# Softmax row sums in windowed attention: five GpSimd adds a step instead of six, and two tiles instead of one summed by TensorE

## What was changed

One constant is lowered. GpSimd then adds tiles 0 to 5 of a step (five additions of two halves instead of six), and the loop of the `rowsum` filler over `range(ADDS + 1, KEYS)` runs over tiles 6 and 7 instead of tile 7 alone. The waits that count `summed`, and the choice between `summed` and `tail_used` for the reuse of a buffer, follow from the same constant.

```diff
 SLOTS = STEPS * KEYS
-ADDS = KEYS - 2
+ADDS = KEYS - 3
 LEAD = 3
```

## The program it belongs to

```python
qkv = jnp.einsum('balc,adc->bald', xa, W_in) + b_in[None, :, None, :]
q, k, v = jnp.split(qkv, 3, axis=-1)
...
scores = jnp.einsum('balhd,bamhd->bahlm', q * scale, k)
attn = jax.nn.softmax(scores, axis=-1)
o = jnp.einsum('bahlm,bamhd->balhd', attn, v).reshape(b, A, L, c)
o = jnp.einsum('balc,adc->bald', o, W_out) + b_out[None, :, None, :]
y = o + xa
mu = jnp.mean(y, axis=-1, keepdims=True)
var = jnp.mean((y - mu) ** 2, axis=-1, keepdims=True)
y = (y - mu) * jax.lax.rsqrt(var + EPS) * gamma + beta
```

## The kernel as it stood

| what | value |
|---|---|
| time, median of 3 runs | 4304.29 us (4301.78 to 4307.34) |
| the profiled execution: its own time, its span | 4305.46 us, 4303.6 us |
| TensorE matmuls busy | 4157.5 us, 97% |
| GpSimd busy | 3672.2 us, 85% |
| VectorE busy | 3262.8 us, 76% |
| ScalarE busy | 2710.2 us, 63% |
| mean granted TensorE clock | 0.988 |
| chain that ended last, by engine | PE 70%; DVE 16%; issue 5%; ACT 5%; POOL 2% |

### Its profile

One profiled execution on the slowest core, in us unless ns is written; L12 is line 12 of the kernel. 1 busy time (PEld: TensorE's weight loads), 2 busy tenths in 40 slices (PEclk: granted clock), 3 DMA queues, 4 the chain that ended last, 5 costly groups with the idle time before them and its releaser, 6 DMA issues.

```text
span 4303.6 us, 62248 instructions
## 1 busy us (share of the span) xinstructions
PE 4157.5 (97%) x23200; PEld 2370.6 (55%) x23200; DVE 3262.8 (76%) x3333; ACT 2710.2 (63%) x4899; POOL 3672.2 (85%) x1609
## 2 busy tenths in 40 slices
PE   7999999999999999999999999999999999999996
PEld 5555555555555555555555555555555555555552
DVE  6777777777777777777777777777787777777772
ACT  3666666666666666666666666666666666666663
POOL 3988888888889888888888898888888888988885
PEclk8999999999999999999999999999999999999997
DMA  5324323333233243233332332432433323323321
GB/s 165 79 70 99 66 74 94 83 81 94 64 92 94 70 99 70 70 94 90 88 85 63 88 94 70 99 70 70 109 78 88 88 60 86 94 70 98 70 60 40
DMA packets 173196, 356.56 MB, mean 83 GB/s; under 512 B 32992, under 2 KB 72032, under 8 KB 172896
## 3 DMA queue, kind: packets, MB, share of 16 engines
q1 hardware_dynamic: 172896, 352.58, 33.2%
HBM read 77.21 MB, written 38.27 MB: 27 GB/s over the span
## 4 chain that ended last, share of the span: by engine, by line
PE 70%; DVE 16%; issue 5%; ACT 5%; POOL 2%; DMA 1%; SPq 0%; POOLq 0%; ACTq 0%
PE ps_s L658 19%; PE ps_m L673 18%; PE ps_o L686 17%; DVE row_neg L627 7%; PE ps_x L749 7%; PE ps_x L730 5%; ACT probs L504 5%; POOL sums L425 2%; DVE y L611 2%; DVE y L608 2%; DVE x_lo L603 1%; DVE parts L541 1%; PE ps_x L738 1%; PE ps_x L760 1%; DVE inv_sum L572 1%
## 5 line engine op out<-in xcount | busy, mean ns | idle before, releaser
L425 POOL TENSOR_TENSOR sums<-sums,probs 128x1024 f32<-128x1024 f32 x1280 | 3005.7, 2387 | 5.2 <-ACT probs L504 5.2
L504 ACT ACTIVATE probs<-ps_s 128x512 f32<-128x512 f32 x4096 | 2291.8, 598 | 1101.5 <-PE ps_s L658 1092.6
L627 DVE TENSOR_REDUCE row_neg<-ps_m 128x1 f32<-128x1024 f32 x2048 | 2432.8, 1213 | 606.5 <-PE ps_m L673 603.1
L658 PE MATMUL ps_s<-q_stack,k_stack 98*128 98x512 f32 x4096 | 1567.9, 438 | 26.9 <-ACT probs L504 14.8
L673 PE MATMUL ps_m<-k_stack,q_stack 96*128 96x512 f32 x4096 | 1150.9, 399 | 17.1 <-DVE row_neg L627 10.4
L425 POOL TENSOR_TENSOR sums<-probs 128x1024 f32<-128x1024 f32 x256 | 607.2, 2391 | 584.7 <-ACT probs L504 584.7
L658 PEld LDWEIGHTS ps_s<-q_stack,k_stack 98*128 98x128 f32 x4096 | 738.0, 189 | 623.9 <-ACT probs L504 321.8
L686 PE MATMUL ps_o<-probs,v 128*32 128x512 f32 x8192 | 989.1, 601 | 0.0
L673 PEld LDWEIGHTS ps_m<-k_stack,q_stack 96*128 96x128 f32 x4096 | 768.0, 190 | 222.5 <-DVE row_neg L627 68.0
L686 PEld LDWEIGHTS ps_o<-probs,v 128*32 128x32 f32 x8192 | 214.2, 109 | 452.4 <-issue 429.6
L730 PE MATMUL ps_x<-attn,wo 128*128 128x512 f32 x512 | 261.4, 613 | 3.5 <-DVE attn L576 2.7
(11 more groups left out here) (88 smaller groups left out, 2164.3 us busy)
## 6 DMA issues: line engine op xcount, KB each, us to landing
q_stack<-parts SPq DMA_DIRECT2D x256, 256.0 KB, 4.1
k_stack<-parts SPq DMA_DIRECT2D x256, 256.0 KB, 4.4
scratch<-in_x SPq DMA_DIRECT2D x32, 1024.0 KB, 7.1
q_stack<-parts SPq DMA_DIRECT2D x256, 128.0 KB, 4.5
k_stack<-parts SPq DMA_DIRECT2D x256, 128.0 KB, 4.0
y<-in_x SPq DMA_DIRECT2D x32, 1024.0 KB, 4.9
scratch<-stat_q SPq DMA_DIRECT2D x256, 128.0 KB, 2.7
out_y<-y SPq DMA_DIRECT2D x32, 1024.0 KB, 4.2
```

Source lines behind the costliest of these rows:

```text
L425: pool.tensor_tensor(acc, first, probs[:, u % PRING, cols], ALU.add).then_inc(summed, 1)
L504: act.activation(probs[:, u % PRING, j * HALF:(j + 1) * HALF], ps_s[:, j % 2, :], ACT.Exp, scale=SCALE).then_inc(exp_done, 1)
L627: dve.tensor_reduce(row_neg[:, step % 2, c:c + 1], ps_m[:, c % 2, :], mybir.AxisListType.X, ALU.max, negate=True).then_inc(chunk_maxed, 1)
L658: pe.matmul(ps_s[:, j % 2, :], k_stack[0:ROWS, s // 2, j, t * P:(t + 1) * P], q_stack[0:ROWS, s // 2, s % 2, j, :], start=True, stop=True) ...
```

## Timing with the edit

New time over old: 1.004, so close to no change.

| what | before | changed |
|---|---|---|
| time, median | 4306.59 us (4301.78 to 4307.34) | 4322.48 us (4320.24 to 4324.9) |
| ratio to before, 95% interval | | 1.004 [1.0026, 1.0055] |
| profiled execution: its time, its span | 4305.46, 4303.6 us | 4322.48, 4320.7 us |
| TensorE matmuls busy | 4157.5 us | 4234.8 us |
| GpSimd busy | 3672.2 us | 3073.2 us |

A forecast was written before the change was run, and what follows sets the result against it. The prediction took TensorE, 97% busy, to bound the kernel. 4304 + 110 - 58 = 4356 us, less a few us for VectorE and ScalarE slack, gave 4353 us, 1.1% slower, between 4330 and 4374 us.

The forecast's parts named there:

- +110 us for a second product with the ones: TensorE's row sums: a second tile's product costs 0.86 us a step, 110 us over 128 steps.
- -58 us for TensorE's waits for GpSimd's sums: Ahead of the product of `sums`: finishing 4.8 us earlier removes all TensorE's waits there, about 58 us.
- a few us: VectorE and ScalarE: a little more slack behind a longer filler, taking the sum from 4356 to 4353 us.
- Nothing hides it: TensorE's row sums: the second tile's 0.86 us is unhidden, as the values' products ahead are already done by TensorE.
- What counts is TensorE's wait: GpSimd: two dropped additions, 4.8 us a step, are worth nothing as busy time; only TensorE's wait before `sums` counts.

## Afterwards

### Why the prediction was wrong

The prediction said slower, 4353 us in a range of 4330 to 4374; measured were 4322.48 us against 4306.59, slower by 16 us. Its sum had three terms: +110 us for a second product with the ones in each of 128 row sums, -58 us for TensorE's waits for GpSimd's sums, which were to vanish, and "a few us" off for slack on VectorE and ScalarE. The first two were right in size: the busy time of these products rose from 133.3 to 243.8 us, and waits of 58.6 us (from start to start) are gone. What failed is the third: it was 34 us. It was small because the prediction held that nothing hides the second product and that GpSimd's length counts only by TensorE's own wait for its sums; neither is quite so.

The main cause of the outcome: TensorE's new product costs 92 us of its 110, and GpSimd's two dropped additions return 76 us instead of 58. Both were measured apart. With the fewer additions alone, and one tile left out of the denominator, the kernel took 4230.4 us; with the second product as well it takes 4322.5 us.

Below, the steps 0 to 3 are the four of each of the 32 (image, area) pairs, and a step's stretch is the time from the start of its row sum (the products with the ones) to the start of the next. A step has eight slots, in each of which TensorE makes four scores.

**"Nothing hides it", of the second product.** Right in steps 0 and 2, wrong in step 3, and in part in step 1. With the fewer additions in place the second product added 27.8 and 28.0 us to the stretches of steps 0 and 2, 21.7 us to those of step 1 and 11.6 us to those of step 3, where it is 27.5 us of work in each. With GpSimd unchanged and the product doubled, step 3 paid 6.3 us; with it left out in step 3 of the changed kernel, the kernel took 10.8 us less.

Two waits hide it in step 3. In 27 of the 32 pairs VectorE is late behind that row sum: it makes the low parts of the next image (2 x 1.22 us) before it comes to the row sums and the maxima, and TensorE, which had been ahead, waited for a maximum later in the same slot. About half of the 0.86 us lies in that wait: from before to changed these stretches grew by 0.41 us each. In three pairs, one ahead of each new area, TensorE waited there for a DMA, the load of the area's `bqk`: 13.2 us in all before, 8.6 us changed. These stretches became 3.1 us shorter in spite of the product. In step 1 most of the hidden part lies at the third score behind the row sum, where ScalarE was late: 0.16 of 0.18 us in the pair that was compared.

**"What counts is TensorE's wait" for GpSimd's sums.** Right in step 2, where the fewer additions alone brought 10.6 us and the waits were 10.0. In step 1 that the wait came back as time was luck, for a second path from GpSimd to TensorE ended just behind the first, and the change happened to shorten that too. VectorE's rescaling of `y` did not get on while GpSimd's last addition ran (mean 2.98 us instead of 1.22 for the first of the two); ScalarE, waiting for it with its affine, gave the exponentials late; and TensorE's third score waited for these. In the pair that was looked at, this held TensorE 0.34 us beyond the wait for the sums: the maxima ahead of that score began at 2105.30 us and take 0.93 us up to their successor, which began at 2106.57.

When GpSimd was kept busy just as long with additions whose result nobody uses, on the changed kernel, the time rose from 4322.5 to 4359.1 us and step 1's stretches to 1054 us, against 1051 before the change and 1017.5 with it, though TensorE never waited for the sums. So without the free rescaling the vanished wait would have brought nothing in step 1.

Of the 34 us that the products and the waits leave open, 14.6 lie in step 1: 8.8 came with the fewer additions, 5.8 are product that was hidden. The other 20.0 lie in step 3: 12.1 in the 27 pairs, 5.6 in the three and 2.3 behind the last row sum of all. Some 4 of these 20 came with the fewer additions: 2 in the 27 pairs (0.08 us each; what brought them was not tried) and 2 behind the last row sum.

The trace had it: rescalings of one shape and one engine with 1.21 and up to 4.6 us beside each other, 137 us in which ScalarE waited for that `y`, and 16% of the chain of waits on VectorE. The page of the changed kernel has 1% there and 92% on TensorE. The Trainium skill, page "SBUF — State Buffer", section "SBUF: two separate sides", says that VectorE and GpSimd share a pair of ports, and that of a VectorE operation with two SBUF inputs and a GpSimd operation that reads SBUF the one that starts first holds it for its whole length. The traces agree: the rescaling, which started while GpSimd's addition ran, ended 1.08 us after that addition before the change, and 1.08 to 1.09 us after it when the late additions were made shorter, though it had then started 1.1 us nearer to their end.

The granted clock has a small part in the difference. Between 120 and 4200 us it was at half only behind the three waits for `bqk`, 20.4 us in the kernel before and 13.6 us in the changed one; 6.8 us fewer at half speed are worth at most 3.4 us (an estimate), and they lie in the 5.6 us of the three pairs. Behind the last row sum the first half-clock stretch was 10.2 us before and 3.4 us changed, and the two groups of output products there took 3.75 and 3.78 us, then 3.38 and 1.98. These are single executions, and the stretches differ from trace to trace (0 to 6.8 us behind the waits for `bqk`), so how much of this the change brings every time is open.

### What to carry to other kernels

Price work that is moved onto the bound engine slot by slot, not by its sum: where TensorE later waits for another engine or for a DMA, the work is partly free (here about half of it in 27 of 32 pairs of one step, and all of it where a load was late), elsewhere it is paid in full. And when an engine's load shrinks, look for all that it releases, not just for the wait with its name on it: here one operation with two very different durations in the trace was the sign of a second path. Of two waits that end together, removing only the one brought nothing: with the additions kept long but TensorE's wait gone, step 1 was as slow as before.

### What the runs showed of the hardware

- A VectorE `tensor_tensor` on two SBUF inputs (128x1024, 1.22 us alone) took 2.98 us on the mean as the first of two rescalings in the kernel before, where it met a GpSimd addition in 31 of 32 pairs, and the trace shows the whole stretch as VectorE's busy time; GpSimd's addition kept its 2.39 us.
- A GpSimd addition of 128x1024 whose two inputs are the same addresses took 1.89 us, with different inputs 2.38 us (medians of 64).
- With GpSimd's late additions and one product, TensorE stood idle for 1.8 to 1.9 us between dense matmuls in step 1; in 24 of 30 pairs 3.4 us or more at a granted clock of 0.50, the 1.2 GHz level, followed, in six with the same idle time none. After some 0.8 us of idle time in the same place, with two products, the clock stayed at 1.00 in all 30. A fall cost about 0.9 us a pair.
